# Score chunks turned by GpSimd during the search, and two shared-network products held until the scans are done

### What does this kernel compute?

```python
logits = flat_x @ gate_w.T
scores = jax.nn.softmax(logits, axis=-1).T
topk_weight, topk_idx = jax.lax.top_k(scores, C)
xg = flat_x[topk_idx]
g = jnp.einsum('ecd,eid->eci', xg, Wg)
u = jnp.einsum('ecd,eid->eci', xg, Wu)
h = jax.nn.gelu(g, approximate=False) * u
eo = jnp.einsum('eci,edi->ecd', h, Wd)
eo = eo * topk_weight[..., None]
flat_out = jnp.zeros_like(flat_x).at[topk_idx.reshape(-1)].add(eo.reshape(-1, d))
...
sg = hidden_states @ Sg.T
su = hidden_states @ Su.T
shared = jax.nn.gelu(sg, approximate=False) * su @ Sd.T
```

### What was edited?

A new tile `by_chunk` holds the chunks with the 32 tokens of an expert side by side. GpSimd copies `chunked` into it ahead of its first shared product, and VectorE's two comparisons read `by_chunk`. GpSimd's loop over the groups is written out, and ahead of the last group's two products it waits for `rank_dve` 6, which the second scan raises.

```diff
+        by_chunk = sb("by_chunk", [P, E, 32])
...
+        chunks_turned = sem("chunks_turned")
...
-            with pool.Fori(0, NG // 2) as h:
-                for k in range(2):
-                    g = 2 * h + k
-                    for c in range(SC):
-                        pool.wait_ge(sh_gelu, SC * g + c + 1)
-                        pool.wait_ge(sh_up, SC * g + c + 1)
-
-
-                        nc.gpsimd.tensor_tensor(shid[:, k, c, :], sgelu[:, c, :], sup[:, c, :],
-                                                ALU.mult).then_inc(sh_hid, 1)
+            pool.wait_ge(chunks_loaded, 16)
+            nc.gpsimd.tensor_copy(by_chunk[:, :, :], chunked[:, :, :].rearrange("p j e -> p e j")).then_inc(chunks_turned, 1)
+
+
+            for g in range(NG):
+                if g == NG - 1:
+                    pool.wait_ge(rank_dve, 6)
+                for c in range(SC):
+                    pool.wait_ge(sh_gelu, SC * g + c + 1)
+                    pool.wait_ge(sh_up, SC * g + c + 1)
+
+
+                    nc.gpsimd.tensor_tensor(shid[:, g % 2, c, :], sgelu[:, c, :], sup[:, c, :],
+                                            ALU.mult).then_inc(sh_hid, 1)
...
-                dve.wait_ge(chunks_loaded, 16)
-                ch = chunked[:, :, :].rearrange("p j e -> p e j")
+                dve.wait_ge(chunks_turned, 1)
+                ch = by_chunk[:, :, :]
```

### What does the profiler show before the change?

One profiled execution on the slowest core, in us unless ns is written; L12 is line 12 of the kernel. 1 busy time (PEld: TensorE's weight loads), 2 busy tenths in 40 slices (PEclk: granted clock), 3 DMA queues, 4 the chain that ended last, 5 costly groups with the idle time before them and its releaser, 6 DMA issues. The chain is left out here.

```text
span 414.8 us, 6828 instructions
## 1 busy us (share of the span) xinstructions
PE 303.6 (73%) x1811; PEld 213.5 (51%) x1811; DVE 239.8 (58%) x807; ACT 175.0 (42%) x432; POOL 265.0 (64%) x285
## 2 busy tenths in 40 slices
PE   3979998873689995489999597859689687960000
PEld 1967787863345663447776364536456255640000
DVE  4754798887786667447776255426546244330194
ACT  2734877772358873144433132313233132210075
POOL 4436665666234343466788887888788888666384
PEclk9998999996599999579999799879989699895555
DMA  8500133322321101154556446354535534233564
GB/s 244 194 27 27 53 101 103 101 89 73 68 26 51 52 26 51 39 155 131 125 117 116 120 83 153 49 113 102 136 49 108 123 68 74 27 30 27 109 189 127
DMA packets 50348, 37.91 MB, mean 91 GB/s; under 512 B 12112, under 2 KB 44880, under 8 KB 50320
## 3 DMA queue, kind: packets, MB, share of 16 engines
q1 hardware_dynamic: 38688, 27.79, 22.8%
q0 software_dynamic: 11264, 8.92, 15.7%
q10 hardware_dynamic: 368, 0.86, 0.6%
HBM read 22.62 MB, written 10.75 MB: 80 GB/s over the span
## 5 line engine op out<-in xcount | busy, mean ns | idle before, releaser
L597 POOL DMA_INDIRECT ffn_sum<-eo,idx_out x64 | 101.4, 1585 | 26.5 <-issue 18.3
L575 POOL DMA_INDIRECT xg<-token_table,idx_in x64 | 67.0, 1047 | 30.5 <-issue 18.0
L1091 ACT ACTIVATE gelu<-bank 128x512 f32<-128x512 f32 x64 | 38.2, 597 | 88.1 <-PE bank L882 82.2
L1483 DVE TENSOR_TENSOR hid<-gelu,bank 128x512 f32<-128x512 f32 x64 | 44.0, 688 | 34.8 <-PE bank L882 34.0
L907 PEld LDWEIGHTS bank<-w_down,hid 128*128 128x128 f32 x512 | 58.9, 192 | 4.2 <-issue 3.2
L907 PE MATMUL bank<-w_down,hid 128*128 128x128 f32 x512 | 59.9, 275 | 0.9 <-issue 0.9
L880 PE MATMUL bank<-xgT_hi,w_gu_hi 128*128 128x512 f16 x128 | 53.5, 418 | 1.5 <-DVE xgT_lo L1448 1.5
L881 PE MATMUL bank<-xgT_lo,w_gu_hi 128*128 128x512 f16 x128 | 53.1, 415 | 0.0
L882 PE MATMUL bank<-xgT_hi,w_gu_lo 128*128 128x512 f16 x128 | 52.5, 410 | 0.0
L559 POOL TENSOR_TENSOR shid<-sgelu,sup 128x512 f32<-128x512 f32 x16 | 21.0, 1314 | 34.4 <-ACT sup L1060 34.4
L1448 DVE TENSOR_TENSOR xgT_lo<-bank,xgT_hi 128x512 f16<-128x512 f32 x16 | 11.1, 691 | 41.1 <-ACT xgT_hi L1082 41.1
(11 more groups left out here) (238 smaller groups left out, 647.8 us busy)
## 6 DMA issues: line engine op xcount, KB each, us to landing
w_gu<-in_w_experts SPq DMA_DIRECT2D x16, 512.0 KB, 4.5
w_down<-in_w_experts SPq DMA_DIRECT2D x16, 256.0 KB, 2.7
x_sb<-in_x SPq DMA_DIRECT2D x8, 256.0 KB, 4.9
xT_now<-xT SPq DMA_DIRECT2D x16, 128.0 KB, 2.0
token_table<-xr SPq DMA_DIRECT2D x16, 128.0 KB, 1.9
xT<-xrT SPq DMA_DIRECT2D x16, 128.0 KB, 2.0
ffn_sum<-sout SPq DMA_DIRECT2D x8, 256.0 KB, 2.3
xT<-ffn_sum SPq DMA_DIRECT2D x8, 256.0 KB, 3.7
```

What stands on the lines that cost most here:

```text
L575: nc.gpsimd.indirect_dma_start(out=xg[:, k, t, :], out_offset=None, in_=table[:, :], in_offset=bass.IndirectOffsetOnAxis(ap=idx_in[:, k4, ...
L597: nc.gpsimd.indirect_dma_start(out=acc[:, :], out_offset=bass.IndirectOffsetOnAxis(ap=idx_out[:, k4, t:t + 1], axis=0), in_=eo[:, k, t, :] ...
L1091: nc.scalar.activation(gelu[:, c % 2, :], bank[2 + c % 2][:, :], ACT.Gelu, scale=1.0 / W_UP).then_inc(gelu_done, 1)
L1483: nc.vector.tensor_tensor(hid[:, kk % 2, c, :], gelu[:, c % 2, :], bank[4 + c % 2][:, :], ALU.mult).then_inc(hid_done, 1)
```

### What were the times without the change?

| | |
|---|---|
| median of 3 runs | 418.75 us (417.4 to 420.83) |
| the profiled execution's own time | 416.5 us |
| its span | 414.8 us |
| granted TensorE clock, mean | 0.868 |
| PE / DVE / ACT / POOL busy | 73% / 58% / 42% / 64% |
| GpSimd's 16 shared products (L559) | 21.0 us busy, 34.4 us idle before them |
| first product starts | 114.8 us |
| `above` / `equal` comparison | 1.28 / 1.01 us |
| first / second scan | 1.21 / 2.22 us |

### What was expected?

The prediction took search, ranks and first gather as one serial chain ahead of the expert stage. Its terms, +4.1 - 1.9 + 1.7 = +3.9 us, gave 422.7 us, range 419.3 to 426.0.

### Did it help?

New time over old: 1.0061, so slower.

The changed kernel takes 421.99 us (median of 20 runs, 418.58 to 470.24) beside 419.09 us before (20 runs, 416.24 to 422.14): a ratio of 1.0061, 95% interval 1.0037 to 1.0086. It is slower by about 2.6 us. The ratio compares fast executions alone: 425.16, 425.43 and 470.24 us, of the changed kernel, fell in a slower state of the chip and count in the median only, so the medians lie 2.9 us apart. The forecast was 422.7 us. The profiled execution of after took 422.89 us, with a span of 421.1 us, against 414.8 before; most of those 6.3 us lie in one place.

A forecast was written before the change was run, and what follows sets the result against it.

The forecast's parts named there:

- The search is delayed by 4.1 us: Search step 3: waiting for the chunk load and copy moves the first output products from 120.75 to about 124.9 us, +4.1 us.
- Nothing wins the delay back: Search behind step 3: every later step is already paced by full TensorE and VectorE work, so the +4.1 us stays.
- 1.9 us removed: Ranks: held products give back 1.0 us and 0.3 on the first comparison, contiguous reads 0.6 more; -1.9 us.
- 1.7 us moved: Behind the second scan: the held products run 2.6 us over small steps and `equal_taken`, which take turns with GpSimd; +1.7 us.
- The way to the other side: Early load and short copy cost the search only 2 us, small steps read PSUM and don't collide; about 418.5 us.

### Why the prediction of 422.7 us was right, and which of its terms was not

The forecast was 3.9 us over the 418.75 us known then; measured were 2.6 us over a 20-run median of 419.09. The main cause of these 2.6 us (421.99 against 419.09 us, ratio 1.0061, interval 1.0037 to 1.0086) is that GpSimd waits for the chunk load ahead of its first shared product. TensorE's program is in order, the first output products need those products, and the sum of the counts of search step 3 stands behind them, on the serial chain. With the copy moved behind the eighth product and all else of the change kept, the ratio was 0.9995 (0.9972 to 1.0017) and the search lasted 45.35 us, as before the change (52.23 and 48.89 us in two traces of the changed kernel).

- *The search is delayed by 4.1 us.* The mechanism was right. The first output products, forecast to start at 124.9 us, started at 124.70 in the first trace of the changed kernel, where the load took 5.6 us instead of 5.1 and the copy 1.04 instead of 1.3, and at 122.63 in a second trace of it. The term was mis-sized, because it took one landing for fixed and had all that follows run at its old speed. Three things were left out. First, TensorE's granted clock falls during or shortly behind the wait: the matmuls up to the sum of step 3 took 5.00 us at 0.53 in the first trace and 4.40 us at 0.61 in the second, against 2.69 us at 1.00 before. Second, the landing of the score store, which the chunk load follows, varies between 4.5 and 6.4 us, and the wait with it, between 2.1 and 4.8 us. Third, GpSimd still waits where one of its products used to hold up VectorE in step 2 of the search, which wins 0.38 us. The search was longer by 6.9 us in the first trace of the changed kernel and by 3.5 in the second: 4.81 us of wait and 2.31 of slower matmuls in the first, 2.08 and 1.71 in the second, less these 0.38, to within 0.15 us.
- *How much of this the clock is.* Two traces with the same wait of 2.1 us and the same program up to the ranks differ in the clock behind it: the search took 48.89 us where the clock fell and 47.24 where it did not, against 45.35 before. So in these the wait cost 1.9 us and the clock 1.65; they are one trace each. With 2.82 us of spare matmuls put into the wait the clock stayed up in the trace and the search was longer by no more than TensorE's delay (3.45 us), and the kernel's ratio was 1.0046 (1.0020 to 1.0073) beside 1.0068 (1.0034 to 1.0101) without them; the timed runs point the same way but don't separate the two. The Trainium skill (TensorE: Matmul & The Clock Gate, Part 1) has the clock at one of two levels, set by how busy the array has been, and says that the same kernel's number of slow matmuls varies from run to run. The traces agree: the same gate product took 1.92 us in one and 1.02 in another.
- *Nothing wins the delay back.* Right for what follows step 3: from the sum of step 3 to the end of the search it is 33.36 us before and 33.37 after.
- *The ranks: 1.9 us removed, 1.7 us moved.* From `least_wide` to the end of the scans 1.95 us went away (the comparisons from 1.28 and 1.01 to 0.69 and 0.68, the second scan from 2.22 to 1.20), and 1.44 came back behind it, where `equal_taken` went from 0.69 to 1.70 us and `wanted_here` from 0.17 to 0.60. The net was 0.5 us won, where 0.2 had been forecast. The mechanism, two-operand VectorE instructions that wait out a GpSimd product, was right on both sides.
- *What the held products are worth.* In five traces with the hold the ranks up to `equal_taken` took 7.55 to 7.56 us, in three without it 7.46 to 7.47: the collision is moved and not removed. The gain of 0.6 us (8.06 to 7.47) is that of the turned layout alone. With the copy late, the ratio was 0.9995 with the hold and 0.9996 (0.9963 to 1.0030) without. Without the hold and with the copy early the ratio was 1.0169 on one chip, and 1.0111 on another, where the changed kernel had 1.0068; the second pair's intervals overlap. Why the first was that large is open: its traced search was as long as that of the changed kernel. The traces differ behind the ranks: from the first gate product of the experts to their last down product it is 193.5 to 194.7 us in the three kernels without the hold and 188.0 to 193.0 in the five with it. But it is 191.7 before the change, which holds nothing either, so a cause in the hold is not shown.
- *The way to the other side.* That the load lands early and the search loses only 2 us, for 418.5 us, was half right: it lost 1.9 us in the trace where the store landed early and the clock stayed up. The other half, small steps that don't collide, did not come: `wanted_here` reads SBUF and took 0.60 us. Its own terms (2.0 lost, 1.9 won) add up to 418.9, not 418.5.

That the time came within 0.7 us of the forecast is in part luck: the clock left out and the landing taken for fixed, with what was won in step 2 and in the ranks, pull in opposite ways. The 6.3 us between the spans of the first two traces are more than the 2.6 us of the timed runs. The first trace of the changed kernel caught the longest store landing (6.4 us) and the lowest clock; the second trace of the changed kernel, with 4.5 us, has a span of 417.6 us. The forecast, taken from the landings of the one trace before, was for a middle case without the clock; how long the wait was and how low the clock in the timed runs, no trace shows; the second trace suggests that a shorter wait and a lower clock offset each other there.

### What carries over to other kernels?

Before a wait is put ahead of an idle-looking engine's first instruction, follow who waits for that engine in program order: GpSimd had 1.6 to 1.8 us of idle time ahead of most products, yet a wait that moved the first of them from 114.8 to 122.2 us stopped TensorE for 4.8, and through it the search. The same copy, four groups later, cost nothing that the timing shows (ratio 0.9995). A wait that opens on the serial path of TensorE may be paid twice, once as time and once as a lower clock for what follows; and a transfer's landing in one trace is one draw, so a sum that rests on it needs a range.

### What did the runs show of the hardware that was not expected?

- TensorE at rest for 2.1 us was followed by matmuls at a granted clock of 0.61 in one execution and of 1.00 in another, with the same instructions in front. In a third, behind 2.24 us of rest, the output products took 1.18 us (1.14 before), and the gate and up products after them 1.90 and 1.89 instead of 1.02 each: there the clock fell when TensorE was already at work again.
- The same store of the scores landed after 4.5, 5.8 or 6.4 us in different traces, while the chunk load behind it took 4.9 to 5.6.
- GpSimd's fp32 copy of 128x512 with 64 bytes between the elements read took 1.04 us, less than its contiguous product of two tiles (1.27). VectorE's comparison took 1.01 us with that stride and 0.68 without.
